# First mixture: the choice of tokens and slots made in twelve pieces beside the second shared expert

### What does this kernel compute?

```python
def _L0_ffn_ref(x, gate_w, gate_b, ew1, ew3, ew2, sw1, sw3, sw2):
    ...
    logits = flat @ gate_w
    scores = jax.nn.softmax(logits.astype(jnp.float32), -1) + gate_b
    _, topi = jax.lax.top_k(scores, K)
    weights = jnp.take_along_axis(logits, topi, axis=-1) * ROUTE_SCALE
    capacity = math.ceil(N * K / n_experts * 1.25)

    def per_expert(gid, w1, w3, w2):
        match = topi == gid
        assigned = match.any(-1)
        w_tok = jnp.sum(jnp.where(match, weights, 0.0), -1)
        wm = jnp.where(assigned, w_tok, -jnp.inf)
        vals, idx = jax.lax.top_k(wm, capacity)
        valid = assigned[idx]
        xs = flat[idx]
        y = _swiglu(xs, w1, w3, w2) * jnp.where(valid, vals, 0.0)[:, None]
        return (idx, y)
    idxs, ys = jax.vmap(per_expert)(jnp.arange(n_experts), ew1, ew3, ew2)
    out = jnp.zeros_like(flat).at[idxs.reshape(-1)].add(ys.reshape(-1, Dx))
    shared = jax.vmap(lambda w1, w3, w2: _swiglu(flat, w1, w3, w2))(sw1, sw3, sw2)
    out = out + shared.mean(0)
```

### Which lines change?

`take` and `slots0` are no longer called for the first mixture. A new class `Placement` holds their work as two generators, one for VectorE and one for TensorE, cut by `yield`. The second shared expert calls `next` on both in each of its first 12 units; for this its first three blocks stand outside the loop. The results of a shared expert lie in two PSUM banks, two in each, and the two banks that this leaves take the counting matmuls. GpSimd waits for `placement.ready` before it scatters.

```diff
--- before.py
+++ after.py
@@ -1131,37 +1131,103 @@
                 ws.low(pool)
 
 
-def slots0(nc, logits, first, second, chosen, rank, r):
-    with ExitStack() as c2:
-        sb2 = lambda n, s, d=F32: c2.enter_context(nc.sbuf_tensor(n, s, d))
-        t1 = sb2("pick_chosen", [P, TT, E0])
-        t2 = sb2("pick_value", [P, TT, E0])
-        kept = sb2("kept", [P, 2, TT])
-        slot = sb2("slot_f32", [P, 2, TT])
-        step_s = c2.enter_context(nc.semaphore("slots_step"))
+class Placement:
+    UNITS = 12
+    def __init__(self, nc, ctx, cst, th, key, logits, first, second, chosen, rank, r):
+        self.cst, self.th, self.key, self.logits = cst, th, key, logits
+        self.first, self.second, self.chosen, self.rank, self.r = first, second, chosen, rank, r
+        sb = lambda n, s, d=F32: ctx.enter_context(nc.sbuf_tensor("pl_" + n, s, d))
+        sem = lambda n: ctx.enter_context(nc.semaphore("pl_" + n))
+        self.a = sb("prefix_sum", [P, E0, TT])
+        self.above = sb("count_above", [P, E0])
+        self.base = sb("expert_base", [P, E0])
+        self.t1 = sb("pick_chosen", [P, TT, E0])
+        self.t2 = sb("pick_value", [P, TT, E0])
+        self.kept = sb("kept", [P, 2, TT])
+        self.slot = sb("slot_f32", [P, 2, TT])
+        self.step_s, self.counted, self.totalled, self.ready = sem("step"), sem("counted"), sem("totalled"), sem("slots_ready")
+    def vector(self, dve, banks):
+        th, key, chosen, rank, r, a = self.th, self.key, self.chosen, self.rank, self.r, self.a
+        step = Steps(dve, self.step_s)
+        thr_f = th.spread(th.thr[:, :].bitcast(F32))
+        flat = lambda t: t.rearrange("p e t -> p (e t)")
         te = lambda t: t[:, :, :].rearrange("p e t -> p t e")
-        with nc.Block() as block:
-            @block.vector
-            def _(dve):
-                step = Steps(dve, step_s)
-                for e in range(E0):
-                    ins = dve.tensor_scalar(rank[:, e, :], rank[:, e, :], float(e * CAP0), None, ALU.add)
-                    step.done(ins)
-                step.wait()
-                for j, pick in enumerate((first, second)):
-                    step.then(dve.tensor_tensor(t1[:, :, :], pick[:, :, :], te(chosen), ALU.mult))
-                    step.then(dve.tensor_reduce(kept[:, j, :], t1[:, :, :], AX.X, ALU.add))
-                    step.then(dve.tensor_tensor(t2[:, :, :], t1[:, :, :], logits[:, :, :], ALU.mult))
-                    step.then(dve.tensor_reduce(r["weight"][:, j, :], t2[:, :, :], AX.X, ALU.add))
-                    step.then(dve.tensor_tensor(t2[:, :, :], t1[:, :, :], te(rank), ALU.mult))
-                    step.then(dve.tensor_reduce(slot[:, j, :], t2[:, :, :], AX.X, ALU.add))
-                step.then(dve.tensor_copy(r["slot"][:, :, :], slot[:, :, :]))
-                step.then(dve.tensor_scalar(kept[:, :, :], kept[:, :, :], -1.0, -2.0 * SLOTS0, ALU.add, ALU.mult))
-                step.then(dve.tensor_tensor(kept[:, :, :], kept[:, :, :], slot[:, :, :], ALU.add))
-                step.then(dve.tensor_copy(r["scatter"][:, :, :], kept[:, :, :]))
+        within, tiles = banks
+        def tile_prefix(n):
+            dve.wait_ge(self.totalled, n)
+            step.then(dve.tensor_copy(a[:, :, :], tiles[:, :].rearrange("p (e t) -> p e t", t=TT)))
+            step.then(dve.tensor_tensor_scan(flat(rank[:, :, :]), self.cst["keep"][:, :], flat(a[:, :, :]), 0.0, ALU.mult, ALU.add))
+        def slot_prefix():
+            step.then(dve.tensor_tensor(rank[:, :, :], rank[:, :, :], a[:, :, :], ALU.subtract))
+            step.then(dve.tensor_tensor(rank[:, :, :], rank[:, :, :], within[:, :].rearrange("p (e t) -> p e t", t=TT), ALU.add))
+        step.then(dve.tensor_tensor(chosen[:, :, :], key[:, :, :], thr_f, ALU.is_gt))
+        dve.tensor_reduce(th.part[:, :], chosen[:, :, :], AX.X, ALU.add).then_inc(self.counted, 1)
+        step.done(dve.tensor_tensor(th.hit[:, :, :], key[:, :, :], thr_f, ALU.is_equal))
+        yield
+        step.then(dve.tensor_scalar(rank[:, :, :], key[:, :, :], NEG, None, ALU.is_gt))
+        step.then(dve.tensor_tensor(th.hit[:, :, :], th.hit[:, :, :], rank[:, :, :], ALU.mult))
+        dve.wait_ge(self.totalled, 1)
+        step.done(dve.tensor_scalar(self.above[:, :], within[:, 0:E0], -1.0, float(CAP0), ALU.mult, ALU.add))
+        step.done(dve.tensor_scalar(self.base[:, :], self.cst["tile_no"][:, 0:E0], float(CAP0), None, ALU.mult))
+        dve.tensor_copy(rank[:, :, :], th.hit[:, :, :]).then_inc(self.counted, 1)
+        yield
+        dve.wait_ge(self.counted, 2)
+        tile_prefix(2)
+        yield
+        slot_prefix()
+        step.then(dve.tensor_tensor(rank[:, :, :], rank[:, :, :], th.spread(self.above[:, :]), ALU.is_lt))
+        yield
+        step.then(dve.tensor_tensor(rank[:, :, :], rank[:, :, :], th.hit[:, :, :], ALU.mult))
+        dve.tensor_tensor(chosen[:, :, :], chosen[:, :, :], rank[:, :, :], ALU.add).then_inc(self.counted, 1)
+        yield
+        dve.wait_ge(self.counted, 3)
+        tile_prefix(3)
+        yield
+        slot_prefix()
+        step.then(dve.tensor_tensor(rank[:, :, :], rank[:, :, :], th.spread(self.base[:, :]), ALU.add))
+        yield
+        for j, pick in enumerate((self.first, self.second)):
+            step.then(dve.tensor_tensor(self.t1[:, :, :], pick[:, :, :], te(chosen), ALU.mult))
+            step.done(dve.tensor_reduce(self.kept[:, j, :], self.t1[:, :, :], AX.X, ALU.add))
+            step.then(dve.tensor_tensor(self.t2[:, :, :], self.t1[:, :, :], self.logits[:, :, :], ALU.mult))
+            step.done(dve.tensor_reduce(r["weight"][:, j, :], self.t2[:, :, :], AX.X, ALU.add))
+            yield
+            step.then(dve.tensor_tensor(self.t1[:, :, :], self.t1[:, :, :], te(rank), ALU.mult))
+            step.then(dve.tensor_reduce(self.slot[:, j, :], self.t1[:, :, :], AX.X, ALU.add))
+            if j == 0:
+                yield
+        step.done(dve.tensor_copy(r["slot"][:, :, :], self.slot[:, :, :]))
+        step.then(dve.tensor_scalar(self.kept[:, :, :], self.kept[:, :, :], -1.0, -2.0 * SLOTS0, ALU.add, ALU.mult))
+        step.then(dve.tensor_tensor(self.kept[:, :, :], self.kept[:, :, :], self.slot[:, :, :], ALU.add))
+        dve.tensor_copy(r["scatter"][:, :, :], self.kept[:, :, :]).then_inc(self.ready, 1)
+        yield
+    def tensor(self, pe, banks):
+        ones, before = self.cst["ones"], self.cst["before"]
+        flat = lambda t: t[:, :, :].rearrange("p e t -> p (e t)")
+        within, tiles = banks
+        yield
+        pe.wait_ge(self.counted, 1)
+        pe.matmul(within[:, 0:E0], ones[:, :], self.th.part[:, :], start=True, stop=True).then_inc(self.totalled, 1)
+        yield
+        for n, counts in ((2, self.rank), (3, self.chosen)):
+            if n == 3:
+                yield
+                yield
+            pe.wait_ge(self.counted, n)
+            pe.matmul(within[:, :], before[:, :], flat(counts), start=True, stop=True)
+            pe.matmul(tiles[:, :], ones[:, :], flat(counts), start=True, stop=True).then_inc(self.totalled, 1)
+            yield
 
 
 def matmul3(pe, out, w_hi, w_lo, x_hi, x_lo, first, last):
@@ -1211,7 +1277,7 @@
                                ALU.subtract).then_inc(self.lo_done, 1)
 
 
-def shared_expert(nc, io, cst, x_sb, xh, xl, ws, e, th, table, ids, scatter, sw):
+def shared_expert(nc, io, cst, x_sb, xh, xl, ws, e, th, table, ids, scatter, sw, placement=None):
 
 
 
@@ -1227,7 +1293,8 @@
         gh = sb("g_hi", [P, HC, 512], F32R)
         gl = sb("g_lo", [P, HC, 512], F32R)
         hb = [ctx.enter_context(nc.psum_tensor(f"sh{e}_h{i}", [P, 2, 512], F32)) for i in range(2)]
-        yb = [ctx.enter_context(nc.psum_tensor(f"sh{e}_y{i}", [P, 512], F32)) for i in range(4)]
+        yb = ctx.enter_context(nc.psum_tensor(f"sh{e}_y", [P, 2, 512], F32)).rearrange("p b (h d) -> p (b h) d", h=2)
+        banks = [ctx.enter_context(nc.psum_tensor(f"sh{e}_beside{i}", [P, 512], F32)) for i in range(2)]
         h_made = sem("h_made")
         silu = sem("silu")
         gated = sem("gated_done")
@@ -1247,6 +1314,7 @@
                 def _(pool):
                     pool.dma_start(table.rearrange("(p c) o -> p (c o)", p=P), cst["zero"][:, 0:SLOTS0 // P]).then_inc(zeroed, 16)
                     pool.wait_ge(zeroed, 16)
+                    pool.wait_ge(placement.ready, 1)
                     for t in range(TT):
                         for j in range(2):
                             pool.indirect_dma_start(out=table, out_offset=bass.IndirectOffsetOnAxis(ap=scatter[:, j, t:t + 1].bitcast(U32), axis=0),
@@ -1255,6 +1323,8 @@
                     pool.wait_ge(scattered, 16 * 2 * TT)
                     pool.dma_start(ids[:, :, :], table.rearrange("(e p j) o -> p e (j o)", p=P, j=NT0)).then_inc(read, 16)
                     pool.wait_ge(read, 16)
+            written = 1 if placement is None else Placement.UNITS // HC
 
             @block.scalar
             def _(act):
@@ -1272,8 +1342,9 @@
```

(36 more changed lines are left out.)

### Where does the old version spend its time?

The page is one execution under the profiler, slowest core; times in us unless marked ns, Lnnn a source line. Parts: engine busy times, 40 slices in busy tenths (PEclk is TensorE's granted clock), DMA queues, the critical chain, the costliest instruction groups (busy, mean ns, idle before and its releaser), DMA issues. The chain is left out here.

```text
span 2819.5 us, 39104 instructions
## 1 busy us (share of the span) xinstructions
PE 2288.2 (81%) x13112; PEld 1654.0 (59%) x13113; DVE 1874.2 (66%) x3473; ACT 1224.0 (43%) x2912; POOL 407.2 (14%) x406
## 2 busy tenths in 40 slices
PE   4999999999999998388779699997455887832697
PEld 3555555555555554267668699997333444421576
DVE  6888888878877885855543355553556888777333
ACT  3444444454444442321112355553435777731132
POOL 0000000000000000200054222220651000014243
PEclk8999999999999999688889899998657999975699
DMA  3667666666766666200000544441644112042131
GB/s 99 143 150 153 149 142 154 153 143 139 155 153 142 151 152 146 100 6 0 0 1 1 123 127 130 129 130 47 167 131 88 32 37 45 1 158 82 57 98 56
DMA packets 130692, 286.84 MB, mean 102 GB/s; under 512 B 28520, under 2 KB 64347, under 8 KB 130540
## 3 DMA queue, kind: packets, MB, share of 16 engines
q1 hardware_dynamic: 112343, 240.10, 35.4%
q0 software_dynamic: 16464, 44.18, 6.3%
q10 hardware_dynamic: 1733, 0.64, 0.1%
HBM read 87.90 MB, written 37.09 MB: 44 GB/s over the span
## 5 line engine op out<-in xcount | busy, mean ns | idle before, releaser
L457 ACT ACTIVATE probs<-tile,neg_max 128x1178 f32<-128x1178 f32 x256 | 318.8, 1246 | 473.9 <-DVE neg_max L546 473.9
L546 DVE TENSOR_REDUCE neg_max<-tile 128x1 f32<-128x1178 f32 x256 | 351.6, 1374 | 159.7 <-PE tile L293 159.4
L333 PE MATMUL out_acc<-probsT,v_pair 128*64 128x256 f32 (+1 forms) x2560 | 384.4, 400 | 26.5 <-DMA probsT<-probs_blocks 26.4
L555 DVE STREAM_TRANSPOSE probs_blocks<-probs 128x1152 f32<-128x1152 f32 x256 | 342.0, 1336 | 0.0
L292 PE MATMUL tile<-k_high_low,q_high_twice 128*128 128x512 f32 (+1 forms) x768 | 291.1, 379 | 7.2 <-ACT probs L457 7.2
L293 PE MATMUL tile<-k_high_low,q_low 128*128 128x512 f32 (+1 forms) x768 | 252.4, 358 | 0.0
L333 PEld LDWEIGHTS out_acc<-probsT,v_pair 128*64 128x64 f32 (+1 forms) x2560 | 142.6, 136 | 161.6 <-issue 86.0
L292 PEld LDWEIGHTS tile<-k_high_low,q_high_twice 128*128 128x128 f32 x768 | 146.1, 190 | 118.9 <-issue 89.9
L2083 ACT ACTIVATE c_exps<-c_s,c_neg_max 128x154 f32<-128x154 f32 x512 | 193.2, 408 | 19.4 <-DVE c_neg_max L2130 17.8
L1051 POOL MEMSET ones<- 128x128 f32 x1 | 0.2, 204 | 1127.1 <-POOLq L205 1127.1
L1271 ACT ACTIVATE sh_gated<-sh_h 128x512 f32<-128x512 f32 x64 | 38.3, 599 | 285.3 <-PE sh_h L1172 285.3
(11 more groups left out here) (441 smaller groups left out, 5538.7 us busy)
## 6 DMA issues: line engine op xcount, KB each, us to landing
probsT<-probs_blocks SPq DMA_DIRECT2D x768, 144.0 KB, 3.7
probsT<-probs_blocks SPq DMA_DIRECT2D x256, 160.0 KB, 3.0
ex_stage<-in_L_ffn_ew SPq DMA_DIRECT2D x48, 512.0 KB, 3.8
y_rows<-ex_y POOLq DMA_DIRECT2D x16, 640.0 KB, 3.2
q_stack<-q_hi SPq DMA_DIRECT2D x16, 512.0 KB, 8.7
w_stage<-in_L_ffn_W SPq DMA_DIRECT2D x16, 512.0 KB, 3.9
x_sb<-in_x SPq DMA_DIRECT2D x4, 1024.0 KB, 13.6
xn_rows<-ln_rows SPq DMA_DIRECT2D x8, 512.0 KB, 2.8
```

The costliest lines, as they stand in the source:

```text
L333: ins = pe.matmul(outp[h * DH:(h + 1) * DH, 0:256], v[0:rows(c), (t // 4) % 2, c, h * DH:(h + 1) * DH], pT[0:rows(c), t % 2, :, c, 2 * h:2 ...
L457: act.activation(probs[:, n % PROBS, 0:KEYS], tile[(5 * t + j) % 2][:, 0:KEYS], ACT.Exp, bias=neg_max[:, t % 2, j:j + 1], accum_out=sums[: ...
L546: dve.tensor_reduce(neg_max[:, t % 2, j:j + 1], tile[(5 * t + j) % 2][:, 0:KEYS], AX.X, ALU.max, negate=True).then_inc(maxed, 1)
L555: dve.transpose(pb[:, t % 2, :, 0:KC - 1, j, :].rearrange("p b c r -> p c b r"), probs[:, n % PROBS, 0:(KC - 1) * P].rearrange("p (c b r) ...
```

### How long did it take before?

| what | value |
|---|---|
| time, median of 3 | 2818.78 us (2816.91 to 2820.22) |
| the profiled execution | 2821.21 us, span 2819.5 us |
| granted TensorE clock, mean | 0.902 of full speed |
| busy: TensorE, VectorE, ScalarE, GpSimd | 81%, 66%, 43%, 14% |
| granted clock 1380 to 1385 us, 1385 to 1430 us, 1446 to 1560 us | 0.53, 0.69, 1.00 |
| TensorE busy in 1385 to 1430 us | 16.36 us of 45 |
| VectorE busy in 1385 to 1430 us | 29.05 us of 45 |
| VectorE, 128x512: plain operation, scan, product with a transposed operand | 0.69, 1.23, 1.03 us |
| VectorE, addition of a block of shared results to x_sb (4 instructions) | 1.41 us |
| second shared expert, one unit where nothing disturbs it (1446.28 to 1450.53 us and on) | 4.2 us |

### What did the forecast say?

Bound by VectorE working alone: the second expert starts 34 us earlier, then takes about 151 us instead of 138. With GpSimd's path ending near 1550, routed experts start 19 to 20 us earlier: 2799 us against 2818.78, range 2793 to 2807.

### Faster or slower?

Change in run time: -0.43%.

The kernel with the change took 2808.68 us (median of 6, 2805.27 to 2811.86), beside 2819.57 us before (median of 6, 2816.91 to 2826.65). The medians differ by 10.9 us, where 20 us were forecast, and the time lies just above the forecast range of 2793 to 2807. The ratio of the two times, over all single runs, is 0.9957, with a 95% interval of 0.9944 to 0.9970, or 8 to 16 us.

A forecast was written before the change was run, and what follows sets the result against it.

The forecast's parts named there:

- end of GpSimd's path: Scatters take 90 us from the first to the read of the ids, which lands some 3 us later, near 1550.
- The work taken out from between the two experts: Between the shared experts, TensorE did only short counting matmuls for 34.6 us; the second expert starts 34 us earlier.
- What TensorE's path gives back: In the second shared expert, added work and stops lengthen it from 138 us to about 151, ending near 1549.
- the counting matmuls: In the second shared expert, TensorE gets two pairs of them, 4 us in all.
- two stops behind VectorE's addition: TensorE idles about 3.5 us at unit 5 and 2.4 at unit 9, as additions to x_sb wait behind a piece.
- the clock: TensorE's clock falls after a stop in the second shared expert, put at 2 to 5 us.
- The slots' time: Slots are ready in unit 10, about 58 us after the second expert's start, near 1456 instead of 1430.8.
- The rival: Busy VectorE stretches the 64 scatters from 1.4 to 2.0 us each; kernel about 2837 us; chance of slower 0.03.
- both paths meeting within a few microseconds: TensorE's path ends near 1549 and GpSimd's near 1550; routed experts start at about 1550, 19 to 20 us earlier.
- the landing: On GpSimd's path, the ids land some 3 us after their read.
- the slack of GpSimd before: The GpSimd queue had over 40 us of slack before the change and has none left after it.
- Nothing behind it changes: From the start of the routed experts on, nothing changes.

### Why was the prediction right in part and wrong in part?

The forecast was 2799 us, 20 us less than before. The kernel took 2808.68 us, 10.9 us less. The main cause of the missing half is the end of GpSimd's path. After the start of the read of the ids (the table of slots, by which the routed experts gather their tokens) GpSimd still waits 4.3 us for them. It then spends 5.46 us in the drain, the instruction with which it closes the block, while every other engine waits. With that drain left out, the first gather of the routed experts came 5.5 us earlier and the kernel took 2799.55 us; with a quarter of the scatters left out, so that GpSimd is no longer last, the gather came 8.4 us earlier, 1.0 us after the shared expert's last addition.

Times below that are said to be counted from the common point start at the end of the first shared expert's last addition, at 1396.65 us in the trace before and 1391.54 us in the trace after.

**The work taken out from between the two experts: right.** The forecast had TensorE start the second shared expert 34 us earlier relative to the first. It did so 34.3 us earlier (0.3 us after the last addition instead of 34.6). This is the source of the gain. With the kernel before and only the four results laid into two banks, the stretch from the common point to the second expert's last addition did not move at all (172.63 us both times).

**What TensorE's path gives back: right.** The second expert was to take about 151 us to its last addition instead of 138. It took 152.0 instead of 138.0, 14.0 us more. The terms were 4 us for the counting matmuls, 3.5 and 2.4 us for two stops behind VectorE's addition, and 2 to 5 us for the clock. In the trace the two pairs take some 1.7 us each (1420.48 to about 1422.2 us for the second), the stops are 3.65 and 2.35 us, and the granted clock after them is 0.69 over 5.5 us and about 0.71 over 6 us, which is 3.4 us lost to it (5.5 x 0.31 + 6 x 0.29). That makes 12.8 of the 14.0 us; the cause of the other 1.2 us stays open.

**The slots' time: right.** They were to be ready 58 us after the start of the second expert, and were after 58.7 us. The 64 scatters, which write the token numbers into the table, took 88.5 us instead of 87.5. The rival was that VectorE, busier beside them, would stretch each from 1.4 to 2.0 us. It had no chance to: the scatters start when the placement is over, and VectorE was busy for 38% of the time beside them (34.42 of 90 us), as before (32.20 of 88 us, 37%).

**The end of GpSimd's path: wrong, and this is the step that failed.** The forecast said that the scatters take 90 us from the first to the read of the ids, that the read lands some 3 us later, near 1550 us, and that the block is then over, with both paths meeting within a few microseconds. Its terms add up to 152.3 us from the common point: slots after 59.3, then 90 and 3. Measured were 160.7 us, 8.4 us more. The drain of 5.46 us was left out altogether, the landing took 4.3 us instead of 3, and the other 1.5 us are mainly the 0.9 us between the slots and the first scatter and the 0.7 us by which the scatters took longer (90.7 us). TensorE's path was over after 152.3 us, so all engines but GpSimd waited 8.4 us for it. For the same reason the slack of GpSimd before was misread: the forecast called it over 40 us, and it was 35 us behind the drain. The profile of before gave no hint of the drain in its busy rows. GpSimd showed 44.45 us of idle time put down to its own queue, and 5.46 us of that was the drain.

The longer landing has a part in it, though the smaller one. The Trainium skill, on its page "DMA: Bandwidth & Descriptors", section "Anatomy of one DMA — SWDGE (gpsimd) path", gives a DMA issued by GpSimd a fixed cost of about 2.0 us, most of it for the write's receipt. The scatters here landed 2.1 to 3.7 us after the start of their issue, the fastest of them near that figure. The read of the ids lies above it: 4.3 us in 20-byte pieces, and 3.3 us when each partition read one piece of 320 bytes.

**Nothing behind it changes: right.** From the first gather to the end it was 1249.2 us before and 1250.2 us after. The kernels without the drain and with an early drain had 1253.3 and 1252.4 us there, so a difference of 1 us is within the spread of single traces.

### What carries over to other kernels?

When work is moved off the path, the next path has to be costed to its very end, and the end of a block is part of it: here an engine that had issued 66 DMAs still drained for 5.46 us before it let the others go. Idle time "put down to its own queue" in a profile may hide such work while there is slack, and it comes into the open once the slack is used up. A path with 35 us of slack can become the last one through a change that delays its end by 23 us and pulls in everything else by 20.

### What did the runs show of the hardware?

GpSimd's drain at the end of a block took time by the number of DMAs that GpSimd had issued since the last one, although all of them had landed: in the traces of this case, 4.15 us for 50 DMAs, 5.27 us for 64, 5.46 us for 66, 6.59 us for 80 and 7.90 us for 96, about 0.082 us for each. With one drain left out, the next came after 162 DMAs and took 7.99 us. Either the growth ends not far beyond 96, or the 66 older ones, all issued at least 390 us before it, no longer counted; no run separates the two. Begun together with the issue of the last DMA, the drain ended 5.70 us after that issue; its first 3.0 us ran beside the landing, and the first gather came 8.1 us after the start of that issue instead of 10.9.

A scatter's issue on GpSimd takes 0.97 us, or about 1.35 us where VectorE runs an operation on two inputs from SBUF beside it. Rows of VectorE and then of GpSimd after:

```profile
1499.99 0.69 DVE L1370 TENSOR_TENSOR sh_gated<-sh_gated,sh_h 128x512 f32<-128x512 f32 x1 [1.60 <-ACT sh_gated L1341]
1500.60 0.69 DVE L1355 TENSOR_TENSOR sh_g_lo<-sh_gated,sh_g_hi 128x512 fp32r<-128x512 f32 x1
```

```profile
1499.49 0.97 POOL L1320 DMA_INDIRECT slot_token<-token,slot_or_beyond  x1 [0.30 <-issue]
1500.77 1.36 POOL L1320 DMA_INDIRECT slot_token<-token,slot_or_beyond  x1 [0.30 <-issue]
1502.43 0.97 POOL L1320 DMA_INDIRECT slot_token<-token,slot_or_beyond  x1 [0.30 <-issue]
```

The scatter of 1499.49 us runs beside `sh_gated`, which reads one input from PSUM, and takes 0.97 us; the next runs beside `sh_g_lo`, which reads both from SBUF, and takes 1.36. Of the 64 scatters after, 22 overlap such an operation, with a median of 1.35 us and at most 1.44; of the other 42 none took more than 1.05 us. Before, it was 21, with a median of 1.32 us, and 43. The Trainium skill, page "SBUF — State Buffer", section "SBUF: two separate sides", says that a VectorE operation with two SBUF inputs and a GpSimd operation that reads SBUF exclude one another from a shared pair of ports; the rows agree with that, at about 0.4 us for each scatter that it hits.
